# A four-layer network on one core: the window mask built once, rope tables loaded and scaled early, shifted turning inside the projection block, clamps on GpSimd, maxima packed closer

## The edit

The mask is built once, at the end of layer 2's first sublayer, and the cleared columns of the probabilities are written once, in a layernorm. The rope tables are loaded during layer 2's first sublayer and scaled on GpSimd at its end (for the second layer, in the feed-forward block before it); VectorE no longer scales them. The separate turning block is gone: its transposes and copies open the projection block. The clamp of the angles moves from VectorE (one operation on 1024 columns) to GpSimd (two on 512). In layer 0 the preparing units are spaced over NI - 6 steps instead of NI - 4 and the output products come two steps later. In layer 3 the two halves of the squares are added on GpSimd, and TensorE sums one half as much. Some buffers are shared to make room (v with the normed tokens, the gated weights with the plain ones).

```diff
@@ -237,13 +237,13 @@
             else:
-                s = (p - 1) * NI + i * (NI - 4) // PREP
+                s = (p - 1) * NI + i * (NI - 6) // PREP
...
             behind_pv[p * NI + first_of[b]].append(("e0", p, b))
-            behind_pv[p * NI + last_of[b] + 9].append(("out", p, b))
+            behind_pv[p * NI + last_of[b] + 11].append(("out", p, b))
+class RopeTables:
+
+    def __init__(self, sp, W):
+        self.W = W
+        self.w = sp.sb("wqkv", [P, 3 * 512])
+        self.tab = sp.sb("rope_tables", [P, 2, NT, 2, 64])
+        self.scl = sp.sb("qk_scales", [P, 2, 2, 64])
+        self.mask = sp.sb("mask", [P, 2, P + 64])
+        self.loaded = [sp.sem(f"tables_loaded_{l}") for l in range(2)]
+        self.masked = sp.sem("window_mask_built")
+
...
+
+        def issue(sync):
+            sync.dma_start(self.tab[:, :, :, :, :], self.W["xpos"]).then_inc(self.loaded[l], 16)
+            for i, name in enumerate(("L2_ffn_q_scale", "L2_ffn_k_scale")):
+                src = self.W[name][l, :]
+                sync.dma_start(self.scl[:, 0, i, :], src.partition_broadcast(P)).then_inc(self.loaded[l], 16)
+                sync.dma_start(self.scl[:, 1, i, 0:32], src[32:64].partition_broadcast(P)).then_inc(self.loaded[l], 16)
+                sync.dma_start(self.scl[:, 1, i, 32:64], src[0:32].partition_broadcast(P)).then_inc(self.loaded[l], 16)
+            sync.dma_start(self.w[:, :], self.W["L2_ffn_wqkv"][l, :, :]).then_inc(self.loaded[l], 16)
+        return issue
+
...
+    def scale(self, nc, pool, l):
+
+        pool.wait_ge(self.loaded[l], 16 * 8)
+        for i in range(2):
+            table = self.tab[:, i, :, :, :]
+            nc.gpsimd.tensor_tensor(table, table, bcast(self.scl[:, i, :, :].unsqueeze(1), [P, NT, 2, 64]), ALU.mult)
+
+    def build_mask(self, nc, pool):
+
+        LOW = -3.0e38
+        mask, KW = self.mask, P + 64
+        nc.gpsimd.memset(mask[:, :, :], 0.0).then_inc(self.masked, 1)
+        pool.wait_ge(self.masked, 1)
+        nc.gpsimd.affine_select(out=mask[:, :, :], in_=mask[:, :, :], compare_op=ALU.is_ge, fill=LOW, base=0,
+                                pattern=[[0, 2], [1, KW]], channel_multiplier=-1).then_inc(self.masked, 1)
+        pool.wait_ge(self.masked, 2)
+        nc.gpsimd.affine_select(out=mask[:, :, :], in_=mask[:, :, :], compare_op=ALU.is_ge, fill=LOW, base=64,
+                                pattern=[[0, 2], [-1, KW]], channel_multiplier=1).then_inc(self.masked, 1)
+        pool.wait_ge(self.masked, 3)
+        nc.gpsimd.affine_select(out=mask[:, 0, :], in_=mask[:, 0, :], compare_op=ALU.is_ge, fill=LOW, base=-64,
+                                pattern=[[1, KW]], channel_multiplier=0)
+
+
+def l2_both(nc, X, K, W):
+
+    with sublayer(nc) as sp:
+        tables = RopeTables(sp, W)
+        l2_attention(nc, X, K, W, tables)
+        l2_transformer(nc, X, K, W, tables)
+
+
+def l2_attention(nc, X, K, W, tables):
...
     with nc.Block() as block:
+        block.sync(tables.load(0))
+
...
@@ -2069,21 +2126,32 @@

         @block.gpsimd
         def _(pool):
+            def clamp(n):
+                a = ang[:, :, blocks[n % NB]]
+                pool.wait_ge(S["red2"], n + 1)
+                nc.gpsimd.tensor_scalar(a[:, 0, :], a[:, 0, :], PI, -PI, ALU.min, ALU.max)
+                nc.gpsimd.tensor_scalar(a[:, 1, :], a[:, 1, :], PI, -PI, ALU.min, ALU.max).then_inc(S["red3"], 1)
+
+            clamp(0)
             for n in range(N):
                 b = n % NB
+                if n + 1 < N:
+                    clamp(n + 1)
                 pool.wait_ge(S["v_copied"], n + 1)
-                if n:
-                    pool.wait_ge(S["red3"], min(n + 2, N))
                 if n >= NB:
                     pool.wait_ge(S["y_ready"], n - NB + 1)
                 pool.wait_ge(S["trig_done"], 2 * (n + 1))
                 if n == 1:
                     pool.wait_ge(loaded, 48)
                     for i in range(2):
-                        nc.gpsimd.tensor_tensor(wog[:, i, :, :], wo[:, :, :], bcast(gate[:, i, :].unsqueeze(2), [P, C, D]), ALU.mult).then_inc(S["gated"], 1)
+                        if i:
+                            pool.wait_ge(S["gated"], 1)
+                        nc.gpsimd.tensor_tensor(wog[i][:, :, :], wo[:, :, :], bcast(gate[:, i, :].unsqueeze(2), [P, C, D]), ALU.mult).then_inc(S["gated"], 1)
                 two_v = bcast(v[:, blocks[b]].unsqueeze(1), [P, 2, BANK])
                 nc.gpsimd.tensor_tensor(prod[:, 0:2, blocks[b]], two_v, cs[:, 0:2, shifted(b)], ALU.mult).then_inc(S["prods"], 1)
                 nc.gpsimd.tensor_tensor(prod[:, 2:4, blocks[b]], two_v, cs[:, 2:4, blocks[b]], ALU.mult).then_inc(S["prods"], 1)
+            tables.build_mask(nc, pool)
+            tables.scale(nc, pool, 0)

         @block.vector
         def _(dve):
@@ -2101,8 +2169,6 @@
                 nc.vector.scalar_tensor_tensor(out=a, in0=r, scalar=-TWO_PI_HI, in1=a, op0=ALU.mult, op1=ALU.add).then_inc(S["red1"], 1)
                 dve.wait_ge(S["red1"], n + 1)
                 nc.vector.scalar_tensor_tensor(out=a, in0=r, scalar=-TWO_PI_LO, in1=a, op0=ALU.mult, op1=ALU.add).then_inc(S["red2"], 1)
-                dve.wait_ge(S["red2"], n + 1)
-                nc.vector.tensor_scalar(a, a, PI, -PI, ALU.min, ALU.max).then_inc(S["red3"], 1)

...
@@ -2165,50 +2231,7 @@
-@scoped
-def transpose_shifted(nc, sp, K, src, dst, tab, scl, tables_loaded, on_sync):
-
-    HF = D // 2
-    turned = sp.ps("turned", [P, NB, BANK])
-    turned_ready = sp.sem("turned_ready")
-    with nc.Block() as block:
-        block.sync(on_sync)
-
-        def scale_table(eng, i):
-            table = tab[:, i, :, :, :]
-            eng.tensor_tensor(table, table, bcast(scl[:, i, :, :].unsqueeze(1), [P, NT, 2, 64]), ALU.mult)
-
-        @block.gpsimd
-        def _(pool):
-            pool.wait_ge(tables_loaded, 16 * 8)
-            scale_table(nc.gpsimd, 1)
-
-        @block.tensor
-        def _(pe):
-            for b in range(NB):
-                for j in range(TPB):
-                    last = nc.tensor.transpose(turned[:, b, j * P:(j + 1) * P], src[:, b * TPB + j, :], K.ident[:, :])
-                last.then_inc(turned_ready, 1)
-
-        @block.vector
-        def _(dve):
-            nc.vector.memset(dst[HF:D, 0:1], 0.0)
-            for b in range(0, NB, 2):
-                dve.wait_ge(turned_ready, b + 1)
-                nc.vector.tensor_copy(dst[0:HF, b * BANK:(b + 1) * BANK], turned[0:HF, b, :])
-                nc.vector.tensor_copy(dst[HF:D, b * BANK + 1:(b + 1) * BANK + 1], turned[HF:D, b, :])
-            dve.wait_ge(tables_loaded, 16 * 8)
-            scale_table(nc.vector, 0)
-
-        @block.scalar
-        def _(act):
-            for b in range(1, NB, 2):
-                act.wait_ge(turned_ready, b + 1)
-                nc.scalar.copy(dst[0:HF, b * BANK:(b + 1) * BANK], turned[0:HF, b, :])
-                nc.scalar.copy(dst[HF:D, b * BANK + 1:(b + 1) * BANK + 1], turned[HF:D, b, :])
-
-
...
@@ -2252,9 +2264,9 @@
                 def load_wo(sync):
                     sync.dma_start(wo[:, :, :], W["L2_ffn_wo"][l, :, :].rearrange("(c f) n -> f c n", f=P)).then_inc(wo_loaded, 16)

-                l2_qkv(nc, K, w, tab, scl, tables_loaded[l], Y, qT, kT, V, rn, load_wo)
-                l2_window_attention(nc, K, W, l, Y, qT, kT, V, rn, wo, wo_loaded)
-            l2_geglu(nc, K, W, l, Y, shifts, load_tables(l + 1) if l + 1 < DEPTH else None)
+                l2_qkv(nc, K, tables, Y, qT, kT, V, rn, load_wo)
+                l2_window_attention(nc, K, tables.mask, prob, Y, qT, kT, V, rn, wo, wo_loaded)
+            l2_geglu(nc, K, W, l, Y, shifts, tables if l + 1 < DEPTH else None)
         with nc.Block() as block:
             @block.vector
             def _(dve):
@@ -2262,11 +2274,13 @@


 @scoped
-def l2_qkv(nc, sp, K, w, tab, scl, tables_loaded, Y, qT, kT, V, rn, load_wo):
+def l2_qkv(nc, sp, K, tables, Y, qT, kT, V, rn, load_wo):


     DH = 64
     HD2 = DH // 2
+    HF = D // 2
+    w, tab = tables.w, tables.tab
     hT = sp.sb("hT", [P, T + 1])
...
@@ -2274,17 +2288,35 @@
+             "summed k_normed turned_ready q_copied k_copied h_turned h_by_dve h_by_act").split()
     S = {n: sp.sem(n) for n in names}

-    transpose_shifted(nc, K, Y, hT, tab, scl, tables_loaded, load_wo)
     psA = sp.ps("qkv", [P, 2, 3, BANK])
     psT = sp.ps("turned", [P, 2, BANK])
     with nc.Block() as block:
+        block.sync(load_wo)
+
+        def shifted_copy(copy, b):
+            lo = b * BANK
+            copy(hT[0:HF, lo:lo + BANK], psT[0:HF, b % 2, :])
+            return copy(hT[HF:D, lo + 1:lo + BANK + 1], psT[HF:D, b % 2, :])
+
         @block.tensor
         def _(pe):
-            pe.wait_ge(tables_loaded, 16 * 8)
+            for b in range(NB):
+                if b >= 2:
+                    pe.wait_ge(S["h_by_dve" if b % 2 == 0 else "h_by_act"], 1)
+                for j in range(TPB):
```

(135 more changed lines are left out.)

13 lines of the change are left out of this document (3 added, 10 removed).

## The computation

```python
def L0_attn(x):                      # 16 heads of 64
    scores = where(causal, q @ k.T / 8, 0.0)      # masked scores count as 0
    return x + layernorm(x + softmax(scores) @ v @ W_O + b_O)

def L2_attn(x):                      # 16 heads x 64 = 8 chunks of 128 channels
    k = exp(1j * (x @ Wk) * 10); v = x @ Wv
    rotors = exp(1j * t * freqs)
    pos = real(cumsum(v * rotors) * conj(rotors)) / sqrt(t + 1)
    assoc = real(cumsum(v * conj(shift(k))) * k) / sqrt(t + 1)
    return (pos * g_pos + assoc * g_assoc) @ Wo

def L2_ffn(x):                       # two layers, 8 heads of 64, windows of 64
    for l in range(2):
        q, k, v = split(shift_token(x) @ wqkv[l])
        q, k = l2norm(q) * q_scale[l], l2norm(k) * k_scale[l]
        q, k = rotary_xpos(q, k)     # q*cos*s + rotate_half(q)*sin*s, k likewise with 1/s
        x = x + local_attention(q, k, v) @ wo[l]
        a, g = split(layernorm(shift_token(x)) @ w1[l] + b1[l])
        x = x + (a * gelu(g)) @ w2[l] + b2[l]
    return x

def L3_attn(x):                      # a state-space mixer
    y = mamba2(x) * silu(z)
    y = y * rsqrt(mean(y * y) + 1e-5) * norm_w @ W_out
    return (y / sqrt(1 + y * y)) @ W_nl + b_nl + x
```

## Where the time went without the edit

| | |
|---|---|
| time, median of 3 runs | 3774.2 us (3764.08 to 3778.49) |
| the profiled execution's own time | 3769.54 us |
| its span in the trace | 3767.7 us |
| busy PE (TensorE) | 3169.8 us, 84% |
| busy DVE (VectorE) | 2403.6 us, 64% |
| busy ACT (ScalarE) | 1737.7 us, 46% |
| busy POOL (GpSimd) | 1817.3 us, 48% |

### One profiled run, no edit

One profiled execution on the slowest core, in us unless ns is written; L12 is line 12 of the kernel. 1 busy time (PEld: TensorE's weight loads), 2 busy tenths in 40 slices (PEclk: granted clock), 3 DMA queues, 4 the chain that ended last, 5 costly groups with the idle time before them and its releaser, 6 DMA issues. The chain is left out here.

```text
span 3767.7 us, 52262 instructions
## 1 busy us (share of the span) xinstructions
PE 3169.8 (84%) x19642; PEld 1732.9 (46%) x19673; DVE 2403.6 (64%) x3843; ACT 1737.7 (46%) x2866; POOL 1817.3 (48%) x1272
## 2 busy tenths in 40 slices
PE   5999999999977798849988997667578778897898
PEld 3333333333323498822224333555347456445666
DVE  6877777777635698863114444999776676687112
ACT  2223333333335576648882223766366466223332
POOL 4567677767782587732212443434463353254000
PEclk9999999999998899979998999788889989898899
DMA  1000000000000000000001000000000100000100
GB/s 43 1 1 1 1 1 1 1 1 1 1 1 26 1 1 1 1 6 1 1 2 54 1 0 17 1 1 1 35 1 6 37 1 8 30 6 1 46 0 11
DMA packets 23513, 33.29 MB, mean 9 GB/s; under 512 B 9530, under 2 KB 19492, under 8 KB 22308
## 3 DMA queue, kind: packets, MB, share of 16 engines
q1 hardware_dynamic: 23268, 30.02, 2.4%
HBM read 28.24 MB, written 1.05 MB: 8 GB/s over the span
## 5 line engine op out<-in xcount | busy, mean ns | idle before, releaser
L576 POOL TENSOR_TENSOR prob_sum<-prob_sum,prob 128x1024 f32<-128x1024 f32 (+3 forms) x264 | 526.3, 1993 | 131.4 <-ACT prob L503 108.9
L503 ACT ACTIVATE prob<-ring 128x1024 f32<-128x1024 f32 (+1 forms) x320 | 286.6, 896 | 639.7 <-PE ring L400 619.2
L669 DVE TENSOR_REDUCE bank_max<-ring 128x2 f32<-128x1024 f32 (+2 forms) x320 | 335.0, 1058 | 83.2 <-PE ring L461 76.9
L397 PE MATMUL ring<-q,k 64*128 64x512 f32 (+3 forms) x1280 | 317.4, 573 | 11.9 <-issue 5.1
L416 PE MATMUL outs<-prob,v 128*64 128x512 f32 (+3 forms) x1280 | 310.3, 564 | 11.6 <-POOL prob L606 11.6
L1444 ACT ACTIVATE prob<-scores 128x1024 f32<-128x1024 f32 (+3 forms) x320 | 266.1, 894 | 42.6 <-PE scores L1385 42.4
L1024 POOL TENSOR_TENSOR all_sums<-sim_tile 128x1024 f32<-128x1024 f32 x128 | 247.8, 1966 | 60.7 <-DVE picked L1108 36.3
L1142 PE MATMUL weights<-diag_rz,picked 128*128 128x128 f32 x2048 | 243.2, 280 | 38.6 <-ACT diag_rz L1052 23.3
L1142 PEld LDWEIGHTS weights<-diag_rz,picked 128*128 128x128 f32 x2048 | 237.3, 195 | 43.4 <-ACT diag_rz L1052 23.8
L2023 PE MATMUL y<-wo_gated,prods 128*128 128x128 f32 x1024 | 167.3, 340 | 106.1 <-DVE prods L2119 106.1
L2023 PEld LDWEIGHTS y<-wo_gated,prods 128*128 128x128 f32 x1024 | 161.2, 252 | 130.8 <-DVE prods L2119 123.7
(11 more groups left out here) (500 smaller groups left out, 7286.0 us busy)
## 6 DMA issues: line engine op xcount, KB each, us to landing
rope_tables<-const_xpos SPq DMA_DIRECT2D x2, 2048.0 KB, 7.2
w_all<-in_L_ffn_W SPq DMA_DIRECT2D x2, 2048.0 KB, 10.7
taps_of_channel<-in_l_taps SPq DMA_DIRECT2D x1, 2048.0 KB, 7.1
w_all<-in_L_ffn_Wd SPq DMA_DIRECT2D x1, 1728.0 KB, 15.9
w_all<-in_L_ffn_Wg SPq DMA_DIRECT2D x1, 1584.0 KB, 7.0
w_all<-in_L_ffn_Wu SPq DMA_DIRECT2D x1, 1584.0 KB, 10.9
wqkv<-in_L_ffn_wqkv SPq DMA_DIRECT2D x2, 768.0 KB, 9.4
X<-in_L_attn_resid_pre SPq DMA_DIRECT2D x1, 1024.0 KB, 4.8
```

Of the source, the lines that this page charges most:

```text
L397: nc.tensor.matmul(ps[:, h * BANK:h * BANK + w], k32[r, p % 2, k * P:(k + 1) * P], q32[r, p % 2, cols], start=True, stop=False)
L503: nc.scalar.activation(prob[:, n % PROBS, :].rearrange(two, h=2)[:, :, 0:w], ring(("qk", n)).rearrange(two, h=2)[:, :, 0:w], ACT.Exp).then ...
L576: nc.gpsimd.tensor_tensor(total[:, :, BANK - w:BANK], before[:, :, BANK - w:BANK], prob[:, n % PROBS, :].rearrange(two, h=2)[:, :, 0:w], A ...
L669: nc.vector.tensor_reduce(bmax[:, :, t, j], both[:, :, 0:w], axis=AX_X, op=ALU.max).then_inc(S["dve_used"], 1)
```

## Measured

The kernel now needs 0.85% less time.

| | before | after |
|---|---|---|
| time, median of 4 runs | 3772.88 us (3764.08 to 3778.49) | 3739.89 us (3737.88 to 3742.9) |
| ratio, 95% interval | | 0.9915 (0.9897 to 0.9933) |
| profiled execution | 3769.54 us | 3741.43 us |
| its span | 3767.7 us | 3739.6 us |
| busy VectorE, GpSimd | 2403.6, 1817.3 us | 2385.0, 1876.8 us |

The account below looks back on a forecast made before the run. The prediction saw several stages with different limits, VectorE setting the pace in layer 2's first sublayer. Savings of 22 + 18 + 4 + 4 + 3 = 51 us gave 3723 us, range 3692 to 3754 us.

Parts of the forecast that it names:

- VectorE sets the pace of layer 2's first sublayer, and the clamp on GpSimd is cheap: Layer 2's first sublayer: GpSimd needs 0.77 us per clamp half, about 6 us an item, well under VectorE's 10.
- The feared slow clamp of 3.5 us: Layer 2's first sublayer: GpSimd clamps at some 3.5 us each, its item 11.3 us, time about 3790 us; no separate chance.
- The clamp's removal saves 32 x 0.69 = 22 us: Layer 2's first sublayer: the clamp leaves VectorE's path, saving 0.69 us in each of 32 items, 22 us.
- The other terms, 29 us in the forecast: Outside the clamp: window-layer heads 18 us, mask and clearing 4, layer 0's packing 4, layer 3's halved sums 3.
- The heads give 9 us each: Heads of layer 2's two window layers: ready tables and no second block save 9 us each, 18 us.
- Mask and clearing give 2 us per layer: Layer 2's two window layers: mask and clearing, beside the first scores, save about 2 us per layer, 4 us.
- Layer 0's packing gives 4 us: Layer 0's attention: closer packing gives the split of the row maxima more time before TensorE needs it, 4 us.
- Layer 3's halved sums give 3 us: Layer 3: halving TensorE's sums of the squares saves about 3 us.
- The added table work costs nothing: GpSimd's two added table operations lie beside VectorE's and TensorE's last items, at no visible cost.

## Review

### Why the prediction was right in direction and range, and 17 us too low

The main cause of the measured 33 us is the shorter head of each of layer 2's two window layers. In the traces the heads fell from 19.7 to 10.5 us and from 14.1 to 8.1 us, 15.2 us together. With the turning in its own block again and the tables scaled in it, the kernel took 3750.6 us in place of 3739.9, so 10.7 us come from these two; another 5.7 us, by the trace, come from loading the tables a sublayer earlier. Closer packing in layer 0 gives 7.3 us (3747.2 us with the old spacing). With the clamp back on VectorE the kernel took 3748.7 us, 8.8 us more, but 3.8 us of these are a product held by the table scaling, which the kernel before did not have; that leaves 5.0 us for the clamp's move. With 2.4 us of mask and clearing, by the traces, this makes 31 us, 2 us less than measured; the medians of such runs are comparable to about 5 us.

- **VectorE sets the pace of layer 2's first sublayer, and the clamp on GpSimd is cheap.** Right. GpSimd's halves took 0.61 us each (0.77 was assumed), its item 5.4 us, and the period of VectorE, 9.9 us, followed VectorE's own operations and not GpSimd's sum. The feared slow clamp of 3.5 us did not appear.
- **The clamp's removal saves 32 x 0.69 = 22 us.** This step failed. The prediction compared GpSimd's sum with VectorE's period and asked only whether GpSimd becomes the limit. It did not ask what GpSimd's work then runs beside. The clamps come first in GpSimd's turn and move its two products 1.1 us later; the second one ends 0.64 us after VectorE's last product starts, and that product takes 2.78 us in place of 2.29, and 3.01 us in every fourth item, whose running sums are shorter. Of 0.69 us per item 0.55 us are given back on the mean. Four items in a row take 39.72 us in place of 40.42, which is 4.7 us from the first product to the 29th, and the whole stretch fell by 3.8 us. With the clamps on no engine the product was at 2.29 us again, these 28 items took 15.3 us less than in the changed kernel, and the kernel took 3722.8 us. So the term came out at 4 to 5 us in place of 22, about 17 us short. The other terms, 29 us in the forecast, came out at 26 us, because layer 0, forecast 3 us too low, made up for half of what the heads, the mask and layer 3 fell short; that this kernel without clamps lands on the forecast of 3723 us is chance. The kernel before showed the hold as well: one product there took 3.62 us in place of 2.29, behind a GpSimd product that had started 0.53 us ahead of it.
- **The end of that stretch.** TensorE's last products ran at a mean granted clock of 0.72 (2669 to 2675 us), before at 1.00 (2679 to 2683 us), and VectorE waited 2.46 us for them in place of 0.83 us. Before them TensorE had waited 3.67 us for VectorE's product, and 3.21 us in the kernel before. Why the clock was lower there was not tried.
- **The heads give 9 us each.** Near: 9.2 and 6.0 us. The prediction named the scaling and the second block, but not the load: in the first layer the scaling began only 5.2 us after the block's first instruction, because the tables had been asked for just before. That wait existed in the first layer alone, which is why the second gained less. It named the early scaling and the missing block together and did not say that either would do. They are substitutes: with late scaling alone the kernel took 3739.0 us, with the turning apart alone 3739.1 us, as fast as with both.
- **Mask and clearing give 2 us per layer.** Too high: 1.2 us per layer by the traces; no run put them back. In the first layer VectorE waited 10.74 us for the mask before, and now waits 9.34 us for the first scores instead.
- **Layer 0's packing gives 4 us.** Mechanism right, size too small. TensorE's wait for the split of the row maxima fell from 17.3 to 5.9 us, 6.7 us came back as waits for GpSimd's diagonal mask, and putting the old spacing back cost 7.3 us. These two waits alone explain 4.7 us; for the rest no wait is named.
- **Layer 3's halved sums give 3 us.** Wrong. From the last mixed chunk to the output projection it was 6.4 us before and 6.1 us after. TensorE's first group of sums did shrink, from 3.55 to 1.83 us, but it started 1.4 us later: GpSimd's additions of the halves are now the last work of the block ahead, and end 3.1 us after that chunk began, where ScalarE's last square had ended after 1.7 us. By the traces; no run put the sums back.
- **The added table work costs nothing.** Nearly so in this kernel, 0.46 us on VectorE's last product (2.75 us in place of 2.29), and by luck of the order. With the clamp on VectorE, GpSimd's scaling started 0.56 us ahead of a product of VectorE and held it to 6.09 us.

### What to carry to other kernels

Before work is moved to GpSimd, lay its timeline beside VectorE's and see which VectorE operations it will newly overlap: the products and table scalings with two SBUF inputs were held until the GpSimd operation was over, while the running sums, whose first operand lies in PSUM, ran beside GpSimd at their own speed. That GpSimd's item (5.4 us) is shorter than VectorE's (9.9 us) says nothing of this. Where two parts of a change each take the same work off the path, count it once.

### What the runs showed of the hardware

- A VectorE product of two SBUF tensors (128x2048, 2.29 us alone) waited for the running GpSimd product and then took its full time. GpSimd ended at 2513.08 us, 2.29 us more is 2515.37, recorded end 2515.22. In the kernel with the clamp back on VectorE one product was held by the table scaling and took 6.09 us in place of 2.29. The Trainium skill, page "SBUF — State Buffer", section "SBUF: two separate sides", says that whichever starts first of a VectorE operation with two SBUF inputs and a GpSimd operation that reads SBUF gets the shared pair of ports for the whole instruction and "the other fully blocks". By that rule, the trace agrees in both cases, within 0.2 us.
- It goes the other way too. While VectorE's product ran, GpSimd's mask select took 2.37 us in place of 0.52, a table scaling 6.58 us in place of 4.52:

```profile
2658.71 0.52 POOL L1964 TENSOR_SCALAR_AFFINE_SELECT mask<-mask 128x384 f32<-128x384 f32 x1 [0.16 <-POOL mask L1962]
2659.37 2.37 POOL L1967 TENSOR_SCALAR_AFFINE_SELECT mask<-mask 128x384 f32<-128x384 f32 x1
```

- The same 32 router products of layer 3's experts took 6.97 us after and 5.06 us before, at mean granted clocks of 0.50 (1.2 GHz throughout) and 0.70. It ate 1.9 us in code that the change does not touch, and it is hardly spread: all seven kernels with the halved sums took 6.96 or 6.97 us in their profiles (the kernel before has one profile). In the 16.1 us of sums and output projections some 35 us ahead of them, TensorE was busy 14.5 us at a clock of 0.74 after, and 15.3 us at 0.87 before; the turning products right ahead ran at 0.50 in both. Whether the missing half of the sums lowered the clock is not shown, as no run put them back.
- Layer 0's attention, with the same instructions in the new spacing, ended anywhere from 1111.3 to 1118.8 us in six profiled executions. Differences under 7 us there need timed runs or a wait that can be named.
